# One block of each one-hot matrix of the first pair made on ScalarE instead of VectorE

**Profile.** The page is one execution under the profiler, slowest core; times in us unless marked ns, Lnnn a source line. Parts: engine busy times, 40 slices in busy tenths (PEclk is TensorE's granted clock), DMA queues, the critical chain, the costliest instruction groups (busy, mean ns, idle before and its releaser), DMA issues.

```text
span 372.7 us, 15089 instructions
## 1 busy us (share of the span) xinstructions
PE 344.3 (92%) x6339; PEld 318.5 (85%) x6339; DVE 255.8 (69%) x760; ACT 166.9 (45%) x216; POOL 262.0 (70%) x282
## 2 busy tenths in 40 slices
PE   7586988699999999999999999999999999999876
PEld 7476777599889998999889998989989998899776
DVE  2999986865679576775679666794759756792121
ACT  3465523744247332754147332545237532455322
POOL 5777777777777777777777777777777777777200
PEclk9989999999999999999999999999999999999999
DMA  7996333832314223231313423261222223121100
GB/s 150 261 248 147 79 89 105 211 90 54 90 49 70 75 59 84 54 90 49 93 49 62 82 58 85 55 87 53 57 83 62 82 55 87 52 55 49 28 0 3
DMA packets 26824, 30.68 MB, mean 82 GB/s; under 512 B 10053, under 2 KB 20805, under 8 KB 26810
## 3 DMA queue, kind: packets, MB, share of 16 engines
q0 software_dynamic: 8768, 17.97, 18.0%
q1 hardware_dynamic: 6554, 7.80, 8.9%
q10 hardware_dynamic: 11488, 4.72, 7.4%
HBM read 30.46 MB, written 0.01 MB: 82 GB/s over the span
## 4 chain that ended last, share of the span: by engine, by line
PE 77%; POOL 13%; issue 5%; DMA 2%; ACT 1%; POOLq 0%; DVE 0%
PE xb L537 37%; PE gb L560 12%; POOL rows L262 12%; PE mb L581 10%; PE tb L545 8%; PE mb L590 6%; DMA rows<-tbl,idx 2%; PE mb L572 1%; PE xb L667 1%; PE mb L600 1%; PE mb L693 1%; POOL h L271 1%; DMA idx<-ids 0%; ACT emb L384 0%; PE tb L667 0%
## 5 line engine op out<-in xcount | busy, mean ns | idle before, releaser
L262 POOL DMA_INDIRECT rows<-tbl,idx x272 | 259.3, 953 | 84.5 <-issue 82.3
L311 DVE TENSOR_SCALAR onehot<-idb,rown 125x256 fp32r<-125x256 uint16 x694 | 214.0, 381 | 68.1 <-PE xb L537 67.9
L537 PE MATMUL xb<-onehot,tab 125*128 125x256 f32 x1388 | 185.5, 288 | 2.0 <-DVE onehot L311 2.0
L537 PEld LDWEIGHTS xb<-onehot,tab 125*128 125x128 f32 x1388 | 171.7, 192 | 4.2 <-issue 2.4
L384 ACT ACTIVATE emb<-tb 128x384 f32<-128x384 f32 (+1 forms) x80 | 85.4, 1092 | 51.5 <-PE tb L545 51.5
L376 ACT ACTIVATE emb<-xb 128x512 f32<-128x512 f32 (+1 forms) x47 | 49.2, 1048 | 68.0 <-PE xb L537 34.3
L560 PE MATMUL gb<-emb 128*32 128x27 f32 x4096 | 54.0, 195 | 8.1 <-issue 2.2
L560 PEld LDWEIGHTS gb<-emb 128*32 128x32 f32 x4096 | 45.0, 108 | 17.9 <-issue 11.9
L545 PE MATMUL tb<-ident,rows 128*128 128x128 f32 x272 | 43.7, 281 | 12.3 <-DMA rows<-tbl,idx 11.7
L545 PEld LDWEIGHTS tb<-ident,rows 128*128 128x128 f32 x272 | 31.2, 142 | 17.7 <-DMA rows<-tbl,idx 11.8
L581 PE MATMUL mb<-h,w1s 128*128 128x256 f32 x168 | 38.6, 379 | 0.0
(11 more groups left out here) (48 smaller groups left out, 71.2 us busy)
## 6 DMA issues: line engine op xcount, KB each, us to landing
idb<-ids_h ACTq DMA_DIRECT2D x14, 320.0 KB, 6.6
rows<-tbl,idx POOLq DMA_INDIRECT x272, 2.5
raw<-tbl SPq DMA_DIRECT2D x4, 448.0 KB
raw<-tbl SPq DMA_DIRECT2D x3, 560.0 KB
h<-tbl SPq DMA_DIRECT2D x2, 448.0 KB
h<-tbl SPq DMA_DIRECT2D x1, 560.0 KB
w1s<-w SPq DMA_DIRECT2D x1, 512.0 KB, 5.9
w2s<-w SPq DMA_DIRECT2D x1, 512.0 KB, 6.8
```

What stands on the lines that cost most here:

```text
L262: pool.indirect_dma_start(out=rows[s][:, j, :], out_offset=None, in_=tables[f][:, :], in_offset=bass.IndirectOffsetOnAxis(ap=idx[s][:, f:f ...
L311: ins = dve.tensor_scalar(onehot[slot][:, i, :], idb[0:KR, f, :], rown[:, tcol[KT[f]] + t:tcol[KT[f]] + t + 1], None, ALU.is_equal)
L537: ins = pe.matmul(dst, tab[f][:, part, t, :], onehot[slot][:, i, :], start=(t == 0 and part == 0), stop=(t == KT[f] - 1 and part == PARTS ...
```

**Starting point.**

| what | before |
|---|---|
| time, median of 3 | 376.8 us (375.41 to 376.93) |
| profiled execution: its own time | 374.55 us |
| profiled execution: span | 372.7 us |
| TensorE matmul busy | 344.3 us, 92% of the span |
| VectorE busy | 255.8 us, 69% |
| ScalarE busy | 166.9 us, 45% |
| GpSimd busy | 262.0 us, 70% |
| TensorE granted clock, mean | 0.995 of full |

**Reference program.**

```python
e = jnp.stack([tbl_0[ids[:, 0]], tbl_1[ids[:, 1]], ..., tbl_26[ids[:, 26]]], axis=1)
interactions = jnp.einsum('bnd,bmd->bnm', e, e)
i, j = jnp.triu_indices(27, k=1)
z = interactions[:, i, j]
h = jnp.concatenate([z, dense_ctx], axis=1)
h = jnp.maximum(h @ W_top1 + b_top1, 0.0)
h = jnp.maximum(h @ W_top2 + b_top2, 0.0)
y = h @ W_top3
```

**Patch.** In the first pair VectorE leaves out the last block of 125 rows of each of the nine features looked up there. ScalarE makes it in two instructions: the square of row number minus id, and then ReLU of one minus that square, which is 1 where they agree and 0 elsewhere. The new instructions of a feature stand in ScalarE's program after the rounding of the table two features on, and ahead of the copies of that feature. TensorE waits for the block just before it uses it. The other seven pairs are as before.

```diff
+KA = 1
+        square = sb("square", [KR, PAIR], fp32)
+        s_oha, s_sq = sem("first_onehot_ends_made"), sem("distances_squared")
 # VectorE, make_onehot
-                    for i in range(KT[f] // 2):
+                    for i in range(KT[f] // 2 - (KA if first and half else 0)):
 # ScalarE
+            def make_onehot_ends(f):
+                n = lookup_number(0, f)
+                if n == 0:
+                    act.wait_ge(s_rown, 1)
+                    act.wait_ge(s_early, 16)
+                elif f in (EARLY, IDA):
+                    act.wait_ge(s_idb[f // IDA], 16)
+
+                wait(act, s_used, n * 2 + (2 - RING))
+
+                wait(act, s_oha, n * KA)
+                slot = block_slot(0, f, 1)
+                for t in range(KT[f] - KA, KT[f]):
+                    at = tcol[KT[f]] + t
+                    act.activation(square[:, :], idb[0:KR, f, :], ACT.Square, scale=-1.0,
+                                   bias=rown[:, at:at + 1]).then_inc(s_sq, 1)
+                    act.wait_ge(s_sq, n * KA + (t - KT[f] + KA + 1))
+                    act.activation(onehot[slot][:, t - KT[f] // 2, :], square[:, :], ACT.Relu, scale=-1.0,
+                                   bias=1.0).then_inc(s_oha, 1)
 # ScalarE, first_step
                     if i + 2 < len(FIRST):
                         round_table(i + 2)
+                    make_onehot_ends(f)
                     if i in GROUP0:
                         copy_transposed(0, *GROUP0[i])
 # TensorE, lookup
                         t = half * (KT[f] // 2) + i
+                        if first and t == KT[f] - KA:
+                            pe.wait_ge(s_oha, (n + 1) * KA)
```

**After the run.** Run time went up by 1.2%.

The changed kernel took 382.06 us (median of four executions, 378.17 to 385.37) beside 376.11 us for the kernel before. The longest of the four ran in a disturbed state and the ratio leaves it out: 1.0119, 95% interval 1.0072 to 1.0166; the other three have a median of 381.00 us. The change made the kernel slower by about 1.2%, or 4.5 us. The profiled execution took 383.13 us, the longest of these three, with a span of 381.3 us and a mean granted clock of 0.973; that of the kernel before, at 374.55 us, was its shortest. So the 8.6 us between the two traces are nearly twice the measured loss, and their differences show where time goes and not how much of it.

The account below looks back on a forecast made before the run. TensorE, hardly stopping from 73 us, sets the end; a last lookup 1.3 to 1.9 us late, partly absorbed by a 1.65 us wait, adds 0.9 us to 376.8: 377.7 us, between 375.2 and 380.6.

Parts of the forecast that it names:

- within 0.5%: Whole kernel: measured time within 0.5% of the kernel before; chance 0.58.
- the case given 0.32: Whole kernel: slower than the kernel before by over 0.5%; chance 0.32.
- the late blocks: First pair: ScalarE makes each feature's last block behind a later table's rounding; last lookup 1.3 to 1.9 us late.
- but at most that 0.58 us of it was being waited for: First pair: VectorE saves about 3.4 us of compares, but TensorE had waited only 0.58 us for a compare, at 41.77.
- The absorption: Before TensorE's unbroken stretch: the 1.65 us wait for gathered rows ahead of 73.21 us takes up part of the delay.
- The price of the two instructions: ScalarE, first pair: a feature's two added instructions take about 0.94 us, from a 128x256 ReLU of 471 ns.

Follow-up runs that it names:

- VectorE's part alone: Kernel before, with VectorE leaving out each first-pair feature's last block, ScalarE making nothing and TensorE multiplying the block before it twice; 381.00 us, ratio 1.0107.

**Why the prediction was right about the sign and wrong about the cause.**

The prediction gave 377.7 us, 0.9 us over the kernel before, with 375.2 to 380.6 us as its range and "within 0.5%" as the likeliest outcome. The measured median, 382.06 us, lies above the range; by the ratio of 1.0119 the loss is 4.5 us of 376.11, which puts 380.6 us, its upper end. The likeliest case did not come; the case given 0.32, slower by over 0.5%, did. That this loss ends at the range's upper end is luck: the late blocks, the only cause in the prediction's sum, made at most about half of it.

**The main cause: gathers held up by subtractions.** In the first pair GpSimd issues one gather after another, 0.30 us apart, and VectorE subtracts a table every few microseconds. A gather that starts inside a subtraction ends 0.82 us after it. Before the change a feature took VectorE as long as three gathers took GpSimd, 3.75 us, each subtraction began just ahead of a gather, and nothing was held while the first six tables were worked through. With one compare less a feature takes 3.33 us, and the first tile lost 5.1 us to six held gathers. Leaving out VectorE's nine compares alone, with nothing added on ScalarE, made the kernel slower by 1.07%; adding, for each feature, a compare that nothing uses to the changed kernel cut its loss from 1.19% to 0.38%; and with the nine compares left out, but a shorter operation (0.69 us) in the subtraction's place, the loss was 0.06% with an interval around zero.

**The step that failed: "but at most that 0.58 us of it was being waited for", so VectorE's part could only help a little.** The prediction saw that TensorE waited for gathers, but its sum left the first pair's gathers where they were and asked only what late ScalarE blocks do to TensorE. It read VectorE's saved 3.4 us as time that is either waited for or not. It did not ask what the engine's new pace would run into. So it put the last lookup of the first pair at 43.1 to 43.6 us, 1.3 to 1.9 us late; it came at 49.93 in the changed kernel, 8.2 us late, and 6.5 us late with VectorE's compares left out and nothing added on ScalarE. The trace of the kernel before held the hint, here of GpSimd and of VectorE: a gather that took 1.57 us where its neighbours took 0.94, ending 0.82 us after a subtraction.

```profile
35.06 1.57 POOL L262 DMA_INDIRECT rows<-tbl,idx  x1 [0.30 <-issue]
```

```profile
34.33 1.48 DVE L295 TENSOR_TENSOR tab<-raw,tab 125x1280 fp32r<-125x1280 f32 x1
```

The prediction's reading that TensorE waited only 0.58 us for compares also passes over a wait of 1.40 us at 10.16; that one was for the first half of the first feature's blocks, which the change leaves as it was.

**How late gathers become lost time.** In the run with VectorE's compares left out and nothing added, the fourth gather of the second tile's first group started 4.55 us late (35.72 against 31.17), its transposes 4.60 us late (41.46 against 36.86), and the last lookup of the pair 6.5 us late (48.28 against 41.77). Of the step from 4.6 to 6.5, about 1.5 us is the slower lookup and transposes, and most of the rest a longer wait for compares ahead of the last lookup (1.06 us against 0.58). The lookup is slower by TensorE's clock. The granted clock between 40 and 50 us (PE busy, PEld, DVE, ACT, POOL; then the clock, DMA share, GB/s) in the kernel before, and then in that run, there also from 43 to 46 us:

```profile
40.00:50.00 10.00, 9.06 (x183) 7.81 (x182) 10.00 (x33) 3.73 (x4) 7.60 (x8) 1.00 0.23 63
```

```profile
40.00:50.00 10.00, 7.48 (x42) 7.27 (x43) 8.20 (x24) 3.41 (x3) 7.72 (x8) 0.67 0.22 66
...
43.00:46.00 3.00, 3.00 (x16) 3.00 (x15) 3.00 (x11) 0.81 (x1) 2.39 (x3) 0.50 0.22 66
```

After standing 3.88 us for the rows, TensorE ran its next lookup at 1.2 GHz, half its full 2.4 GHz (granted clock 0.50): 4.55 us for 20 matmuls instead of 2.88. Afterwards, on balance, hardly anything gives the time back: the first layer starts 6.2 us later (79.76 against 73.60), and that execution's span is 6.7 us longer.

**The absorption was a fair idea of too small a size.** The prediction let the 1.65 us wait for rows at 73.21 us, just ahead of the first layer, swallow part of the delay. That wait was indeed gone, but against 6 to 8 us of delay it is little, and the weights, loaded once the first pair's products are done, came later too: in the changed kernel TensorE waited 1.35 us for the last of the first layer's parameters at 81.27 us.

**The late blocks were right as a mechanism, and a side cause.** The prediction had the last one-hot block of each feature, now made by ScalarE, come late where it stands behind the rounding of a later table. It put the seventh feature's near 39.2 us, or 0.5 us sooner if the table landed earlier; the rounding began 0.98 us later than before, the block was made from 39.69 to 40.11, and TensorE waited 1.31 us for it. It missed the longest such wait, 4.33 us for the first feature's block behind the rounding of the third table. With VectorE's pace kept by the unused compare and the blocks late the loss was 0.38%, with an interval from 0.05% to 0.71%; with the blocks made early too, 0.07% and an interval around zero. That puts the late blocks at 0.3%. With VectorE's quick pace the difference between late and early blocks was 1.19% against 0.62%, so 0.6%; against the 1.07% without any blocks it is 0.1%. The intervals of each pair overlap, so how much the late blocks cost beside the gathers stays open. The price of the two instructions was right: 0.49 and 0.42 us, where 0.94 us had been taken for the pair.

**What stays open.** That the hold comes from the place where VectorE and GpSimd reach SBUF is argued, not shown: the runs show only that it lasts until the operation ends. Nor is it shown why a gather that starts within 0.02 us of a subtraction is not held. Why the two engines fell into step before is not shown either; the subtraction takes 1.27 us where a gather starts with it and 1.21 to 1.23 us where one starts inside it, so a small delay in that direction may be what keeps them together.

**What to carry to other kernels.**

Where one engine issues indirect gathers without a pause, their schedule depends on what VectorE runs beside them: compare the lengths of single gathers in the timeline, and set each long one against VectorE's operations at that time. Taking work from an engine that is not the limit changes its pace, and with it which of its operations meet another engine's; an added idle instruction that restores the old pace is a cheap test of that. An instruction added to an engine that works in order should stand ahead of its next wait for a load, not behind it: here that took TensorE's waits for ScalarE's blocks from 6.2 us to none.

**What the runs showed of the hardware.**

- A gather of 128 rows that GpSimd starts while VectorE runs a subtraction with both inputs in SBUF ends 0.82 to 0.83 us after the subtraction, in all the cases of 14 to 30 us in the changed kernel; a free one takes 0.94 us. One that starts within about 0.02 us of the subtraction's start is not held (0.94 us at 14.94, subtraction from 14.93). The Trainium skill, page "SBUF — State Buffer", section "Who interferes with whom", says that a VectorE instruction with two SBUF inputs contends with a GpSimd instruction that reads SBUF. The held gathers, which take their row numbers from SBUF, agree with that (1.76 us at 18.47 in the changed kernel instead of 0.94). The same page's section "SBUF: two separate sides" says that whichever of the two starts first keeps the other out until it has finished. The traces agree with that only in part: with VectorE's part alone a subtraction that started at 6.66 us, inside a gather (6.13 to 7.07), took 1.22 us, where one that started at 9.99 with no gather running took 1.21; there the measurement decides. The section "Who interferes with whom" also tells of a probe in which such an instruction did not stall a DMA, and infers that it leaves the writing of descriptors alone; these gathers were held, and for them the measurement decides.
- An operation with one input, put in the subtraction's place, half-words in and fp32r out, took 0.69 us for 1024 elements a partition and held gathers as well. One that started inside it ended 0.82 us after it (18.16 + 1.16 = 19.32; the operation ended at 18.50).
- After a wait of 3.88 us TensorE ran the lookup behind it at a granted clock of 0.50, the lower level of 1.2 GHz: 4.55 us, where the same lookup had taken 2.88 us.
